# Three staging buffers for the channel products, in a loop body of six channels

## What was changed

`prod` has three buffers in place of two, and the semaphores of the stores are three. A loop body, in which buffer numbers are fixed, must then cover a multiple of both 2 and 3 channels: it has six, so that what was indexed by `ch.k` is indexed by `ch.k % U` (`hi`, `lo`, PSUM, still two) or `ch.k % DEEP` (`prod`, `stored`). The first 12 channels and the last 8 stand outside the loop, where before it was the first 2 and the last 2; the loop runs 18 times where before it ran 62 times.

```diff
     U = 2
+    DEEP = 3
+    BODY = U * DEEP
...
-        prod = sb("prod", [P, U, RT, N])
+        prod = sb("prod", [P, DEEP, RT, N])
...
-        stored = [sem(f"p2_stored{n}") for n in range(U)]
+        stored = [sem(f"p2_stored{n}") for n in range(DEEP)]
...
             def upper(ch):
-                if ch.k == 0:
+                if ch.k % 2 == 0:
...
-                    act.activation(hi[ch.k][:, side].rearrange("p t (i z) -> p (t i) z", z=2), part(ch, side), ACT.Copy).then_inc(hi_done, 1)
+                    act.activation(hi[ch.k % U][:, side].rearrange("p t (i z) -> p (t i) z", z=2), part(ch, side), ACT.Copy).then_inc(hi_done, 1)
...
-                after(act, stored[ch.k], ch.group(U) * 16)
-                act.activation(prod[:, ch.k, 0, :], ps[ch.k * RT][:], ACT.Copy).then_inc(copied_a, 1)
+                after(act, stored[ch.k % DEEP], ch.group(DEEP) * 16)
+                act.activation(prod[:, ch.k % DEEP, 0, :], ps[ch.k % U * RT][:], ACT.Copy).then_inc(copied_a, 1)
...
-                              prod[:, ch.k]).then_inc(stored[ch.k], 16)
+                              prod[:, ch.k % DEEP]).then_inc(stored[ch.k % DEEP], 16)
...
-            steps(act, step, C, U, 1)
-            for k in range(U):
-                act.wait_ge(stored[k], 16 * (C // U))
+            steps(act, step, C, BODY, 1, first=2)
+            for n in range(DEEP):
+                act.wait_ge(stored[n], 16 * len(range(n, C, DEEP)))
...
-                        after(dve, stored[ch.k], ch.group(U) * 16)
-                    last = dve.tensor_copy(prod[:, ch.k, r, :], ps[ch.k * RT + r][:])
+                        after(dve, stored[ch.k % DEEP], ch.group(DEEP) * 16)
+                    last = dve.tensor_copy(prod[:, ch.k % DEEP, r, :], ps[ch.k % U * RT + r][:])
...
-            steps(dve, step, C, U, 1)
+            steps(dve, step, C, BODY, 1, first=2)
...
-            steps(pe, step, C, U, 0)
+            steps(pe, step, C, BODY, 0, first=2)
```

More of the change, by code:

```diff
@@ L613, in lower @@
                         after(dve, summed, ch.number(-RT, RT))
-                    dve.tensor_tensor(lo[ch.k][:, side].rearrange("p t (i z) -> p (t i) z", z=2), part(ch, side),
-                                      hi[ch.k][:, side].bitcast(F32).rearrange("p t (i z) -> p (t i) z", z=2),
+                    dve.tensor_tensor(lo[ch.k % U][:, side].rearrange("p t (i z) -> p (t i) z", z=2), part(ch, side),
+                                      hi[ch.k % U][:, side].bitcast(F32).rearrange("p t (i z) -> p (t i) z", z=2),
                                       ALU.subtract).then_inc(lo_done, 1)
@@ L638, in step @@
                     return
-                k = ch.k
+                k = ch.k % U
                 pe.wait_ge(lo_done, ch.number(2, 2))
```

## The program it belongs to

```python
x = _ln(act, ln_g, ln_b)
left = m * (x @ Wl + bl) * jax.nn.sigmoid(x @ Wgl + bgl)
right = m * (x @ Wr + br) * jax.nn.sigmoid(x @ Wgr + bgr)
gate = jax.nn.sigmoid(x @ Wg + bg)
out = jnp.einsum('bikc,bjkc->bijc', left, right)
out = (_ln(out, cg, cb) @ Wo + bo) * gate
x = x0 + out
...
x = x + experts(x)
```

## The kernel as it stood

| | value |
|---|---|
| time, median of 3 | 3264.96 us |
| time of the profiled execution | 3269.12 us |
| span in the profile | 3267.4 us |
| PE / DVE / ACT / POOL busy, whole span | 86% / 81% / 72% / 61% |
| `multiply`: first to last matmul | 1072.1 to 1777.0 us |
| `hi` (L582), 256 of them | 1230 ns each |
| `lo` (L614), 256 of them | 1355 ns each |
| DMA loads of `raw`, 96 of 1536 KB | 8.2 us median from issue to landing |
| DMA stores of `prod`, 128 of 576 KB | 7.4 us median from issue to landing |

### Profiler output for the unedited kernel

The page is one execution under the profiler, slowest core; times in us unless marked ns, Lnnn a source line. Parts: engine busy times, 40 slices in busy tenths (PEclk is TensorE's granted clock), DMA queues, the critical chain, the costliest instruction groups (busy, mean ns, idle before and its releaser), DMA issues. The chain is left out here.

```text
span 3267.4 us, 78518 instructions
## 1 busy us (share of the span) xinstructions
PE 2824.7 (86%) x17591; PEld 2330.5 (71%) x17591; DVE 2645.2 (81%) x7714; ACT 2340.4 (72%) x5479; POOL 1979.0 (61%) x4474
## 2 busy tenths in 40 slices
PE   6999999999994889888988888888888888888835
PEld 4777777777773788888987776667676667666713
DVE  5888888888883566666665899999999999999952
ACT  5899999999993455545555888888888888888820
POOL 4777777777772000000000888888888888888861
PEclk8999999999997899999999999999999999999967
DMA  3877777777777888888985865555555556555536
GB/s 86 232 231 231 231 231 231 231 231 231 231 231 248 302 310 319 328 323 323 328 309 201 283 175 165 169 172 169 166 171 171 167 168 173 167 167 171 145 107 240
DMA packets 861513, 715.93 MB, mean 219 GB/s; under 512 B 19910, under 2 KB 807884, under 8 KB 849164
## 3 DMA queue, kind: packets, MB, share of 16 engines
q1 hardware_dynamic: 809740, 639.20, 63.5%
q10 hardware_dynamic: 51200, 75.51, 6.2%
q0 software_dynamic: 512, 0.53, 0.1%
HBM read 412.49 MB, written 302.25 MB: 219 GB/s over the span
## 5 line engine op out<-in xcount | busy, mean ns | idle before, releaser
L410 DVE SCALAR_TENSOR_TENSOR stage<-ps_w,mask_T,gates 128x256 f32 (+1 forms) x1152 | 489.4, 478 | 107.9 <-ACT gates L514 107.6
L614 DVE TENSOR_TENSOR lo<-raw,hi 128x1152 fp32r<-128x1152 f32 x256 | 336.2, 1355 | 211.9 <-ACT hi L582 138.2
L646 PE MATMUL ps_p<-hi 128*128 128x384 f32 x1152 | 403.6, 350 | 115.5 <-DVE lo L614 113.8
L870 ACT ACTIVATE xn<-x,x_shift,x_scale 128x128 f32<-128x128 f32 x1152 | 482.4, 490 | 16.1 <-DMA x<-in_x_dram 16.1
L478 PE MATMUL ps_w<-w_hi,xT_hi 128*128 128x512 f32 x1152 | 487.3, 423 | 0.0
L302 POOL TENSOR_TENSOR small<-small,minus_half 128x12 f32<-128x12 f32 x196 | 452.3, 2308 | 28.2 <-issue 0.4
L767 POOL MEMSET minus_half<- 128x12 f32 x1 | 0.1, 108 | 773.3 <-POOLq L532 773.3
L582 ACT ACTIVATE hi<-raw 128x1152 fp32r (+1 forms) x256 | 302.1, 1230 | 223.6 <-PE ps_p L650 166.0
L480 PE MATMUL ps_w<-w_hi,xT_lo 128*128 128x512 f32 x1152 | 456.6, 396 | 0.0
L479 PE MATMUL ps_w<-w_lo,xT_hi 128*128 128x512 f32 x1152 | 455.2, 395 | 0.0
L499 ACT ACTIVATE xn<-xin,small 128x128 f32<-128x128 f32 x960 | 411.0, 488 | 45.8 <-POOL small L444 37.8
(11 more groups left out here) (177 smaller groups left out, 6511.6 us busy)
## 6 DMA issues: line engine op xcount, KB each, us to landing
sides_scratch<-stage SPq DMA_DIRECT2D x144, 1024.0 KB, 6.7
raw<-sides_scratch SPq DMA_DIRECT2D x96, 1536.0 KB, 8.2
xin<-in_x_dram SPq DMA_DIRECT2D x192, 384.0 KB, 6.9
product_scratch<-prod ACTq DMA_DIRECT2D x128, 576.0 KB, 7.4
prodT<-product_scratch SPq DMA_DIRECT2D x192, 384.0 KB, 4.1
x<-in_x_dram SPq DMA_DIRECT2D x192, 384.0 KB, 4.7
out_dram<-x SPq DMA_DIRECT2D x192, 384.0 KB, 3.2
w_a<-in_L_ffn_weight_dram SPq DMA_DIRECT2D x8, 2048.0 KB, 13.0
```

The source lines that it names most:

```text
L410: dve.scalar_tensor_tensor(stage[:, bass.ds(buf, 1), t, :, :, ii // 2, :, ii % 2].rearrange("p b s g c -> p (b s g) c"), ps_w[tile][:, 0:2 ...
L646: pe.matmul(ps[k * RT + r][:], hi[k][:, 0, t, at], hi[k][:, 1, t, :], start=(t == 0), stop=False)
L870: last = act.activation(xn[:, pair.k % 2, h, t, :], xin[:, pair.k, h, t * C:(t + 1) * C], ACT.Identity, bias=x_shift[:, bass.ds(row, 1), t ...
```

## On the chip

The kernel now needs 2.2% less time.

The kernel after takes 3189.4 us (median of 4 runs, 3188.1 to 3191.8) against 3263.5 us (median of 4, 3255.1 to 3265.6): 74 us less, ratio 0.9778 with a 95% interval of 0.9760 to 0.9797.

The account below looks back on a forecast made before the run. The prediction took the channel products to be held by the hi/lo chain plus 71 us of stalls, mostly from waits for stores. 71 - 14 = 57 us off 3265 gave 3208 us, range 3188 to 3245 us.

Parts of the forecast that it names:

- ScalarE's waits for stores set the stalls: Channel products: ScalarE's row block 0 copy waited 150.8 us in 59 waits for stores, delaying the next hi, lo, TensorE.
- the 71 us: Channel products: stalls, most beginning at the stores, between the 706.94 us span and 636 us at the undisturbed pace.
- the undisturbed pace: Channel products without stalls: 9.94 us for two channels, 4.97 us each, set by the chain through hi and lo.
- one more buffer gives 11.6 us and covers nearly all stores: Stores of prod: a third buffer extends the 6.7 us to land to 11.6, against 7.4 median and 13.2 at most.
- 14 us of the 71 would stay: Channel products: 14 us kept for ScalarE waits moving to the loads of raw and for the stage's ends.
- the fewer loop iterations give nothing: Loop of the channel products: no gain, as engines reach the jump while others still work.
- The strongest way to end slower: Six-channel bodies cost 0.1 us a channel, DMA returns the stall as raw waits: about 3278 us; slower had chance 0.04.

## Review

### Why the prediction was right in its way and short in its size

The main cause of the gain is that ScalarE and VectorE no longer wait for the stores of the products before they copy out of PSUM. With three buffers, all the new loops, and only the copies made to ask for the store of two channels back, the kernel took 1.0001 times the time of before (0.9987 to 1.0015), and the whole gain of 74 us was gone. The new loop body with two buffers gave 0.9990 (0.9975 to 1.0004).

**That ScalarE's waits for stores set the stalls, and that they hand on to hi, lo and TensorE.** Right. Those waits of ScalarE's copy fell from 150.8 to 32.2 us, VectorE's from 50.2 to 0.4 us, and the stage of the channel products from 706.9 to 628.5 us. Less than the sum of the waits came back, since much of each wait lies where ScalarE would have stood idle for TensorE anyway. The right measure was the 71 us by which the stage lay above 636 us, its time at the undisturbed pace, and not the 150.8. The prediction doesn't say that these 71 us hold a cost of the clock: TensorE's granted clock was 0.96 in the stage before and 1.00 after. It ran about 48 us at the lower level (1.2 GHz) behind the stalls, which is some 24 us of lost work by estimate, and its busy time fell by 25 us.

**That one more buffer gives 11.6 us and covers nearly all stores.** The time is right, the coverage is not. The copy that reuses a buffer came 11.6 us behind the issue of the store in the median, but at the faster pace 36 of 128 stores took longer than that to land (18 did before), 8.4 us in the median and 13.9 at most. So 34 copies still waited, 12 of them for more than 1 us and none for more than 2.5. A store was not made faster by the change. The late ones cost nothing: with each load of `raw` cut to half of its columns there were nearly no such waits (1.6 us in all), and the stage was as long (628.0 us). The forecast took the waits to be nearly gone; it held because those that stayed are short.

**That 14 us of the 71 would stay, as waits for the loads and at the stage's ends.** This term was too large. In the kernel after ScalarE waits for `raw` only ahead of the first channel; its line of `hi` has one such wait:

```profile
  DMA raw<-sides_scratch: 49.8, 1
```

What is left is about 5 us, by estimate: 20 straight-line channels at 4.68 us and 108 in the loop at 4.91 make 624 us of the 628.5. The DMA engines ran at 0.97 of their time and 362 GB/s in the middle of the stage, and still didn't set the pace. Eight channels move 14.2 MB; at the 4.91 us that a channel takes in the loop that is 360 GB/s. The suspicion had substance further on. With 54 more channels as straight-line code, whose 4.68 us a channel ask for 378 GB/s, stores took up to 17.5 us, ScalarE waited 59.2 us for them, and the stage took 641.0 us, 13 us more than in the kernel after, with its 12 channels ahead of the loop. With half of the loads the same kernel's stage took 613.5 us. Whether the DMA engines alone are what can't keep up there, or a fetch of the longer program that is late beside full loads has a part in it, stays open.

The Trainium skill, "DMA: Bandwidth & Descriptors", in the section "Issuing engines are not separate DMA queues", says that DMAs run on the same 16 DMA engines and interleave, whichever engine issued them. The trace agrees: stores are issued by ScalarE and loads by SyncE, yet halving the loads alone brought the stores of the two-buffer kernel from 7.4 to 5.3 us.

**That the undisturbed pace stays at 4.97 us a channel, and that the fewer loop iterations give nothing.** This is the other part of the miss. The prediction had 636 us for 128 channels; at the paces of the kernel after it is 624. It is not the jump at the end of the loop that counts but the code in it. Straight-line channels take 4.68 us, in which TensorE has no gap, and the change made 20 of the 128 straight-line where 4 were before: about 16 x 0.27 = 4 us. A channel in the loop takes 4.95 us with a body of two (the kernel before with half loads) against 4.91 with a body of six, some 4 us over 108 channels; no run has the old body with three buffers, so this share is an estimate from the paces. The remaining 3 us or so lie in what the prediction read: a pair of channels of 9.94 us, where the mean in the loop of the kernel before with half loads is 9.91, and four channels that were straight-line already before. That the chain through `hi` and `lo` sets the pace is right for the loop; in straight-line code TensorE's 27 matmuls do, 0.173 us apart. With half loads, 66 channels ahead of the loop in place of 12 brought the time from 3188.2 to 3173.3 us, which shows the difference of the two forms by itself. With two buffers the new body gave nothing measurable: while the stores set the time, a faster pace between the stalls is not seen.

The sum for the stage: 57 us was forecast. About 9 us more came back of the stalls and ends (5 us left, not 14), and about 12 us came from the pace (636 to 624), which makes the 78.4 us of the two windows. The medians of the whole program differ by 74 us. Both misses lie on the same side, so the measured 3189.4 us is 19 us below the 3208 of the forecast and only 1.4 us inside the range of 3188 to 3245 us; that it falls inside is in part luck. The strongest way to end slower had the longer bodies cost 0.1 us a channel and DMA give the stall back; neither happened.

### What to carry to other kernels

When an in-order engine waits for a store before it may reuse a buffer, compare the time from the issue to the reuse with the landing times under load, median and maximum, and add a buffer if the landing is longer. Here 6.7 us stood against 7.4 and 13.2, and one buffer more made it 11.6. The gain was what the stage lay above its undisturbed pace, and not the sum of the waits. A cheap test of such a cause is to keep the new buffers and ask for the old store: if the gain goes, it was the wait. Before making a stage faster still, work out the rate of DMA that the new pace needs: here a pace of 360 GB/s went through without cost, and one that asks for 378 brought the stalls back and lost more than it had won.

### What the runs showed of the hardware

A DMA share of 0.97 over 250 us at 362 GB/s did not bound the stage; the same stage with half of the loads was no faster (628.5 and 628.0 us). I had taken a share that high as a limit.

Address sums in registers stand where the chain through `hi` and `lo` is longer. From the start of `hi` to the start of `lo` it takes 1.26 us in straight-line code and 1.62 us in the loop, in the kernel after. In the straight-line code `hi` starts at 1115.63 and `lo` at 1116.89; in the loop `hi` starts at 1204.46 (its row stands with ScalarE's timeline above) and `lo` at 1206.08:

```profile
1115.63 1.23 ACT L584 ACTIVATE hi<-raw 128x1152 fp32r<-128x1152 f32 x1 [1.95 <-PE ps_p L652]
```

```profile
1116.89 2.63 DVE L616 TENSOR_TENSOR lo<-raw,hi 128x1152 fp32r<-128x1152 f32 x2 [0.78 <-ACT hi L584]
```

```profile
1206.08 2.63 DVE L616 TENSOR_TENSOR lo<-raw,hi 128x1152 fp32r<-128x1152 f32 x2 [1.15 <-ACT hi L584]
```

The line's own answer for the whole kernel lists the register operations of VectorE's sequencer (count, min/median/max ns, first and last start), here in the kernel after (L616) and in the kernel before (L614):

```profile
L616 DVEq FUSED_REGOPS  x324: 57/63/253, 1131.3 to 1658.9; - x162
```

```profile
L614 DVEq FUSED_REGOPS  x372: 57/103/253, 1086.2 to 1765.7; - x186
```

After the change they occur only between 1131.3 and 1658.9 us, where the loop runs. Both kernels have three to a channel of the loop, and their median is longer with the body of two, 103 against 63 ns; there `lo` starts 1.75 to 1.79 us behind `hi`, in the median of the loop's even and odd channels, against 1.62 to 1.71 with the body of six. That they are what delays `lo` is read from these lines; no run took them out alone, and the straight-line form also has waits on constants in place of registers.
